# The squares of the keys as three bf16 parts, and a new order of a slot's work, in a gated cross attention

### Which function is being tuned?

```python
q = (hidden_states @ Wq + bq).reshape(b, s, NH, HD).transpose(0, 2, 1, 3)
k = (encoder_hidden_states @ Wk + bk).reshape(b, se, NKV, HD).transpose(0, 2, 1, 3)
v = (encoder_hidden_states @ Wv + bv).reshape(b, se, NKV, HD).transpose(0, 2, 1, 3)
k = jnp.repeat(k, GROUPS, axis=1)
v = jnp.repeat(v, GROUPS, axis=1)
q = _rmsnorm(q, qn_w)      # x * rsqrt(mean(x * x) + 1e-6) * w
k = _rmsnorm(k, kn_w)
scores = jnp.einsum('bhsd,bhed->bhse', q, k) * scale
scores = scores + attention_mask[:, None, :, :]
probs = jax.nn.softmax(scores.astype(jnp.float32), axis=-1).astype(q.dtype)
out = jnp.einsum('bhse,bhed->bhsd', probs, v)
return out.transpose(0, 2, 1, 3).reshape(b, s, NH * HD) @ Wo
```

### Which lines change?

The keys leave PSUM three times: as a bf16 square, as an f32 square and as keys. GpSimd subtracts the bf16 square from the f32 one, rounds the rest to bf16 (the second part) and subtracts again (the third part). TensorE sums the three parts by 36 bf16 products with a column that holds 1/128. In the loop the first keys of the next slot go directly behind the scores, six value products of the slot before go ahead of the spread of its sums, one between that and the transposes of the maxima, and five behind those; the sums of the squares come after all three thirds of the values, and the last third of the exponential after `deviations` and the last values. The output projection uses another bank of PSUM; the first level of the tree of maxima is cut in other pieces.

```diff
@@ -225,13 +225,15 @@
         bv = sp.sb("bv", [P, NKV])
         bvw = sp.sb("bvw", [P, NKV, P])
         qkn = sp.sb("qkn", [P, 3])
+        mean16 = sp.sb("mean16", [P, 1], BF16)
         eps = sp.sb("eps", [P, 1])
+        ksd = sp.sb("ksd", [P, KC])
         mt = sp.sb("mt", [P, KC, S])
         cx = sp.sb("cx", [P, 2, DC, SE])
         QT = sp.sb("QT", [P, NH, T])
         KT = sp.sb("KT", [P, SE])
-        ksq = sp.sb("ksq", [P, SE])
-        ksd = sp.sb("ksd", [P, KC])
+        ksq = sp.sb("ksq", [P, 2, BANK])
+        ksplit = sp.sb("ksplit", [P, 3, SE], BF16)
         krs = sp.sb("krs", [P, KC])
         V = sp.sb("V", [P, 2, KC, HD])
         sc = big[:, 0:KC * W].rearrange("p (c q) -> p c q", c=KC)
@@ -293,8 +294,26 @@
         @block.gpsimd
         def _(pool):
             pool.memset(eps[:, :], RMS_EPS).then_inc(set_up, 1)
-
+            pool.memset(mean16[:, :], 1.0 / HD).then_inc(set_up, 1)
+
+            def split_squares(s):
+
+                for m in range(NP):
+                    at, w = parts[ORDER[m]]
+                    k = NP * s + m
+                    part = slice(at, at + w)
+                    pool.wait_ge(ksq_done, k + 1)
+                    rest = ksq[:, k % 2, 0:w]
+                    pool.tensor_tensor(rest, rest, ksplit[:, 0, part], ALU.subtract).then_inc(split_own, 1)
+                    pool.wait_ge(split_own, 2 * k + 1)
+                    pool.tensor_copy(ksplit[:, 1, part], rest).then_inc(split_own, 1)
+                    pool.wait_ge(split_own, 2 * k + 2)
+                    pool.tensor_tensor(ksplit[:, 2, part], rest, ksplit[:, 1, part], ALU.subtract).then_inc(split_done, 1)
+
+            split_squares(0)
             for s in range(NSLOT):
+                if s + 1 < NSLOT:
+                    split_squares(s + 1)
                 pool.wait_ge(exp_done, 3 * (s + 1))
                 if s:
                     pool.wait_ge(sum_spread, s)
@@ -343,6 +362,8 @@
                         pe.wait_ge(q_done, 4 * NT)
                     elif i == 0:
                         pe.wait_ge(neg_done, s)
+                    elif i == 1:
+                        pe.wait_ge(wo_evac, sum(1 for at in PROJECTED if at < s - 1))
                     elif i == 2 and s >= 2:
                         pe.wait_ge(sum_copied, s - 1)
                     if s:
@@ -365,12 +386,16 @@
                 mm.then_inc(v_ready, 1)
 
             def square_sums(s):
-                pe.wait_ge(k_done, NP * (s + 1))
+                pe.wait_ge(split_done, NP * (s + 1))
                 if s:
                     pe.wait_ge(sub_done, 3 * s)
+                else:
+                    pe.wait_ge(set_up, 3)
                 for c in range(KC):
                     n = rows_of(c)
-                    mm = pe.matmul(MB[0:n, c:c + 1], ksq[:, c * P:c * P + n], ones[:, 0:1], start=True, stop=True)
+                    for i in range(3):
+                        mm = pe.matmul(MB[0:n, c:c + 1], ksplit[:, i, c * P:c * P + n], mean16[:, :],
+                                       start=(i == 0), stop=(i == 2))
                 mm.then_inc(ks_ready, 1)
 
             def scores(s):
@@ -414,17 +439,16 @@
 
             def spread_max(s):
                 pe.wait_ge(diag_done, s + 1)
-                pe.wait_ge(k_sd, s + 1)
-                pe.wait_ge(wo_evac, sum(1 for at in PROJECTED if at < s))
+                pe.wait_ge(k_rs, s + 1)
                 pe.matmul(MB[:, 0:W], ones[0:S, :], dg[:, :, :].rearrange("p h q -> p (h q)"),
                           start=True, stop=True).then_inc(neg_spread, 1)
 
             def project_out(s):
                 n = PROJECTED[s]
                 pe.wait_ge(o_evac, s)
-                pe.wait_ge(k_sd, s + 2)
+                pe.wait_ge(k_done, NP * (s + 2))
                 for h in range(NH):
-                    mm = pe.matmul(MB[:, 0:D], OT[:, h, n * P:(n + 1) * P], wo[:, h, :], start=(h == 0), stop=(h == NH - 1))
+                    mm = pe.matmul(bank[4][:, 0:D], OT[:, h, n * P:(n + 1) * P], wo[:, h, :], start=(h == 0), stop=(h == NH - 1))
                 mm.then_inc(wo_ready, 1)
 
             def project_last(groups):
@@ -459,20 +483,22 @@
                 scores(s)
                 if s == 0:
                     constant()
+                if s + 1 < NSLOT:
+                    project_keys(s + 1, (0,))
                 if s:
                     weigh(s - 1, range(THIRD))
+                    weigh(s - 1, range(THIRD, 6))
                     spread_sum(s - 1)
-                    weigh(s - 1, range(THIRD, KC))
+                    weigh(s - 1, range(6, 7))
                 turn_max(s)
-                if s + 1 < NSLOT:
-                    project_keys(s + 1, (0, 1))
+                if s:
+                    weigh(s - 1, range(7, KC))
                 spread_max(s)
                 if s + 1 < NSLOT:
-                    project_keys(s + 1, (2,))
-                    project_values(s + 1, 0)
-                    project_values(s + 1, 1)
+                    project_keys(s + 1, (1, 2))
+                    for j in range(3):
+                        project_values(s + 1, j)
                     square_sums(s + 1)
-                    project_values(s + 1, 2)
                 if s in PROJECTED:
                     project_out(s)
             pe.wait_ge(o_evac, NSLOT - 2)
@@ -532,9 +558,10 @@
                     invert_queries(n)
 
             def invert_keys(s):
-                dve.wait_ge(k_sd, s + 1)
+                dve.wait_ge(ks_ready, s + 1)
                 if s:
                     dve.wait_ge(s_evac, KC * s)
+                dve.wait_ge(k_sd, s + 1)
                 dve.reciprocal(krs[:, 0:KC - 1], ksd[:, 0:KC - 1])
                 dve.reciprocal(krs[0:KR, KC - 1:KC], ksd[0:KR, KC - 1:KC]).then_inc(k_rs, 1)
 
@@ -555,12 +582,13 @@
                 dve.wait_ge(s_evac, KC * (s + 1))
                 if s:
                     dve.wait_ge(max_turned, s)
-                dve.tensor_tensor(mxd[:, :, :], sc[:, 0:6, :], sc[:, 6:12, :], ALU.max).then_inc(tree_own, 1)
-                dve.wait_ge(tree_own, 3 * s + 1)
-                dve.tensor_tensor(mxd[:, 0:3, :], mxd[:, 0:3, :], mxd[:, 3:6, :], ALU.max).then_inc(tree_own, 1)
-                dve.wait_ge(tree_own, 3 * s + 2)
+                dve.tensor_tensor(mxd[:, :, :], sc[:, 0:3, :], sc[:, 3:6, :], ALU.max).then_inc(tree_own, 1)
+                for i in range(2):
+                    dve.wait_ge(tree_own, 4 * s + i + 1)
+                    dve.tensor_tensor(mxd[:, :, :], mxd[:, :, :], sc[:, 6 + 3 * i:9 + 3 * i, :], ALU.max).then_inc(tree_own, 1)
+                dve.wait_ge(tree_own, 4 * s + 3)
                 dve.tensor_tensor(mxc[:, :], mxd[:, 0, :], mxd[:, 1, :], ALU.max).then_inc(tree_own, 1)
-                dve.wait_ge(tree_own, 3 * s + 3)
+                dve.wait_ge(tree_own, 4 * s + 4)
                 dve.tensor_tensor(mxc[:, :], mxc[:, :], mxd[:, 2, :], ALU.max).then_inc(max_done, 1)
                 dve.wait_ge(max_turned, s + 1)
                 if s:
@@ -588,11 +616,11 @@
                 dve.wait_ge(sum_copied, s + 1)
                 if s:
                     dve.wait_ge(o_evac, s)
-                dve.reciprocal(rin[:, :], total[:, :]).then_inc(inverted, 1)
+                dve.reciprocal(total[:, :], total[:, :]).then_inc(inverted, 1)
                 dve.wait_ge(inverted, s + 1)
                 dve.wait_ge(pv_done, s + 1)
                 dve.tensor_tensor(OT[:, G * g:G * (g + 1), b * S:(b + 1) * S], OB[:, 0:W].rearrange("p (h q) -> p h q", h=G),
-                                  rin[:, :].rearrange("p (h q) -> p h q", h=G), ALU.mult).then_inc(o_evac, 1)
+                                  total[:, :].rearrange("p (h q) -> p h q", h=G), ALU.mult).then_inc(o_evac, 1)
 
             def result(i, at):
                 n, r = i, rows_in(i)
@@ -662,7 +690,11 @@
                 if s:
                     act.wait_ge(ks_ready, s)
                     act.wait_ge(s_ready, KC * s)
-                act.activation(ksq[:, at:at + w], bank[3 + i][:, 0:w], ACT.Square, bias=bk[:, g:g + 1])
+                act.activation(ksplit[:, 0, at:at + w], bank[3 + i][:, 0:w], ACT.Square, bias=bk[:, g:g + 1])
+                k = NP * s + m
+                if k >= 2:
+                    act.wait_ge(split_done, k - 1)
+                act.activation(ksq[:, k % 2, 0:w], bank[3 + i][:, 0:w], ACT.Square, bias=bk[:, g:g + 1]).then_inc(ksq_done, 1)
                 act.activation(KT[:, at:at + w], bank[3 + i][:, 0:w], ACT.Identity, bias=bk[:, g:g + 1]).then_inc(k_done, 1)
 
             def values(s, j):
@@ -679,9 +711,8 @@
                 act.wait_ge(ks_ready, s + 1)
                 if s:
                     act.wait_ge(k_rs, s)
-                act.activation(ksd[:, 0:KC - 1], MB[:, 0:KC - 1], ACT.Sqrt, bias=eps[:, :], scale=1.0 / HD)
-                act.activation(ksd[0:KR, KC - 1:KC], MB[0:KR, KC - 1:KC], ACT.Sqrt, bias=eps[0:KR, :],
-                               scale=1.0 / HD).then_inc(k_sd, 1)
```

(26 more changed lines are left out.)

### What did one profiled run look like?

One profiled execution on the slowest core, in us unless ns is written; L12 is line 12 of the kernel. 1 busy time (PEld: TensorE's weight loads), 2 busy tenths in 40 slices (PEclk: granted clock), 3 DMA queues, 4 the chain that ended last, 5 costly groups with the idle time before them and its releaser, 6 DMA issues. The chain is left out here.

```text
span 3122.8 us, 49540 instructions
## 1 busy us (share of the span) xinstructions
PE 2607.5 (83%) x19489; PEld 1664.1 (53%) x19489; DVE 2394.6 (77%) x3187; ACT 1710.3 (55%) x1821; POOL 1506.8 (48%) x659
## 2 busy tenths in 40 slices
PE   8999999999999997879947677676766776677689
PEld 3666666666666664667733444444444444444456
DVE  6566666566666664329989999999999999999642
ACT  4343334333443332113347888888888888888620
POOL 0123222232232222103326888788778888888710
PEclk9999999999999998889978999999899989998789
DMA  3000000000000000528867898888788878887520
GB/s 137 1 20 0 20 1 19 2 18 20 1 19 1 1 1 1 193 73 195 190 170 133 164 164 145 161 155 153 140 155 163 158 125 156 161 161 136 102 71 11
DMA packets 781416, 288.66 MB, mean 92 GB/s; under 512 B 714560, under 2 KB 762752, under 8 KB 780800
## 3 DMA queue, kind: packets, MB, share of 16 engines
q1 hardware_dynamic: 781184, 285.50, 44.6%
HBM read 94.87 MB, written 19.76 MB: 37 GB/s over the span
## 5 line engine op out<-in xcount | busy, mean ns | idle before, releaser
L1702 DVE CUSTOM_DVE_ANT_0 a_sc<-a_banks,all_sq 128x1536 f32<-128x1536 f32 (+1 forms) x800 | 1279.5, 1658 | 24.3 <-PE a_banks L1748 20.2
L1638 POOL TENSOR_SCALAR a_pt<-a_pp 128x3072 bf16<-128x3072 uint8 x400 | 1091.1, 2751 | 230.8 <-DMA a_pp<-a_pi 224.0
L1656 ACT ACTIVATE a_pi<-a_sc,a_nb 128x2888 uint8<-128x2888 f32 x400 | 1076.0, 2691 | 17.0 <-DMA a_pp<-a_pi 3.1
L1748 PE MATMUL a_banks<-all_area 128*128 128x512 f16 (+1 forms) x2304 | 635.8, 387 | 376.7 <-DVE a_mx L1702 342.4
L301 POOL TENSOR_TENSOR all_big<-all_big 128x2400 f32<-128x2400 f32 x32 | 168.5, 5265 | 871.0 <-ACT all_big L689 871.0
L1785 PEld LDWEIGHTS a_banks<-a_vb,a_pt 128*128 128x128 bf16 (+1 forms) x9216 | 368.1, 97 | 218.0 <-POOL a_pt L1638 43.8
L1748 PEld LDWEIGHTS a_banks<-all_area 128*128 128x128 f16 x2304 | 167.1, 99 | 559.5 <-DVE a_mx L1702 416.9
L1785 PE MATMUL a_banks<-a_vb,a_pt 128*128 128x16 bf16 (+1 forms) x9216 | 382.0, 171 | 29.4 <-POOL a_pt L1638 29.3
L386 PE MATMUL a_banks<-a_QT,a_KT 128*128 128x400 f32 (+1 forms) x768 | 281.9, 520 | 0.7
L400 PE MATMUL a_banks<-all_big,a_V 128*128 128x400 f32 (+1 forms) x768 | 278.7, 509 | 0.0
L548 DVE SCALAR_TENSOR_TENSOR all_big<-a_banks,a_krs,a_mt 128x400 f32<-128x400 f32 (+1 forms) x384 | 241.5, 633 | 45.3 <-PE a_banks L386 33.9
(11 more groups left out here) (253 smaller groups left out, 3011.5 us busy)
## 6 DMA issues: line engine op xcount, KB each, us to landing
a_cx<-in_ctxT SPq DMA_DIRECT2D x8, 1444.0 KB, 5.9
all_area<-k_split SPq DMA_DIRECT2D x64, 180.5 KB, 3.7
a_kl<-k_split SPq DMA_DIRECT2D x16, 722.0 KB, 6.7
k_split<-kv_kT SPq DMA_DIRECT2D x44, 256.0 KB, 3.6
all_area<-in_ctxT SPq DMA_DIRECT2D x20, 512.0 KB, 4.2
m_wi<-in_wi SPq DMA_DIRECT2D x8, 1024.0 KB, 6.8
m_wo<-in_wo SPq DMA_DIRECT2D x8, 1024.0 KB, 9.1
a_pp<-a_pi SPq DMA_TRANSPOSE x400, 3.7
```

The lines of the kernel that those rows point to most:

```text
L1638: pool.tensor_scalar(pt[:, g], pp[:, g].bitcast(U8).rearrange("p b (q s) -> p b s q", s=2), 1.0, 0.0, ALU.mult, ALU.add).then_inc(conv_don ...
L1656: act.activation(pi[:, g, 0:RK], sc[:, (NR * t + g) % NPAIR, :], ACT.Exp, bias=nb[:, t % 2:t % 2 + 1], scale=1.0, accum_out=sums[:, j % 3, ...
L1702: dve.tensor_tensor_reduce(sc[:, (NR * t + g) % NPAIR, UAT[s]:UAT[s] + w], flat[:, s * 3 * BANK:s * 3 * BANK + w], sq[:, column[t]:column[ ...
L1748: mm = pe.matmul(psum[:, b, 0:w], qb[:, par, g, qt * P:(qt + 1) * P], kb[:, par, at:at + w], start=True, stop=True)
```

### How fast was the old version?

| what | value |
|---|---|
| time, median of 3 (lowest, highest) | 3122.16 us (3117.82, 3123.39) |
| the profiled execution: its time, its span | 3124.51 us, 3122.8 us |
| TensorE products (PE), busy | 2607.5 us (83%) |
| TensorE weight loads (PEld), busy | 1664.1 us (53%) |
| VectorE (DVE), busy | 2394.6 us (77%) |
| ScalarE (ACT), busy | 1710.3 us (55%) |
| GpSimd (POOL), busy | 1506.8 us (48%) |
| granted TensorE clock, mean, as a share of the full one | 0.934 |

### Faster or slower?

New time over old: 1.0105, so slower.

The changed kernel took 3153.74 us (median of 4, 3152.69 to 3157.47) against 3121.38 us for the kernel before (median of 4: one more execution than in the table above), a ratio of 1.0105 with a 95% interval of 1.009 to 1.0119: about 32 us slower, where 42 us less had been forecast.

What follows compares the result with a forecast made beforehand. TensorE was taken to set the first attention's pace. Nearly 2.2 us a slot gained, less 0.8 taken back, gave 1.4 us over 31 slots, 42 us: 3080 us, 8 times in 10 between 3050 and 3112 us.

Steps and rivals of the forecast that it cites:

- What TensorE would be spared: First attention, per slot: work leaving TensorE and waits removed, together nearly 2.2 us.
- the square sums as bf16 products: TensorE's column sums of squares: 24 passes of about 2.75 us become 36 bf16 passes of about 1.7 us.
- a wait before them: TensorE's waiting before the column sums of the squares, some 0.3 us, counted among what leaves.
- a wait before the third score chunk: Scores' third chunk waited 0.79 us for ScalarE, still in the exponential's last third; moving that third last gains this.
- the slot before: First attention in the old kernel: TensorE sets the pace at about 32.6 us a slot, for 32 slots.
- What would come back from the splitting: GpSimd splits each part: three 512-column operations take 3 to 3.9 us; a wait of 0.1 to 1.1 us.
- The danger that the forecast named for a slower kernel: GpSimd's mixed f32/bf16 operations half as long again: TensorE waits over 3 us per slot, about 3160 us; slower 0.09.
- ScalarE's table load before the roots: The deviations may have their table load on the path, before the third score chunk; no separate size given.
- the length of GpSimd's sum: GpSimd's sum, 10.3 us, ends 14.4 to 15.7 us into the scores; TensorE wants it at 14.3.

### Why was the prediction wrong?

**The main cause.** The changed kernel is slower because GpSimd's sum of the exponentials and VectorE's tree of maxima now run at the same time, both with two inputs in SBUF, and take turns rather than run side by side. The order before kept them apart, but for some 0.3 us in five slots: the last third of the exponential ended just as the scores began, and GpSimd's sum ran while VectorE took scores out of PSUM, where neither held up the other (the sum took 10.3 us; a score chunk took 634 ns beside GpSimd's work and 634 ns without it). With the last third moved behind the last values, the sum starts about 4.4 us into the scores; its last three operations grew from 4.8 to 7.3 us on average, and TensorE, which sets the pace, stood idle 3.3 us before the product that spreads the sums, in nearly every slot without an output projection. With the tree replaced by one reduction that has a single input, everything else as in the change, the kernel took 3084.74 us; with the maxima taken over two chunks, and so almost no tree, 3038.64 us, against 3153.74 us for the change. So the meeting cost, by estimate, about 115 us, the difference of the last two. The estimate takes it that a tree which met nothing would cost TensorE nothing: it would take 5.4 us, as in the kernel before, and with the two-chunk maxima TensorE asks for them 7.1 us after the last scores are out of PSUM. No run had the whole tree without the meeting.

**What TensorE would be spared: the products right in kind, the waits misread, the clock left out.** The forecast took nearly 2.2 us a slot as what could go at most: 1.05 from the square sums as bf16 products, some 0.3 from a wait before them, and 0.79 from a wait before the third score chunk. The products gave more: the 36 bf16 ones hold TensorE for 1.07 us, from their start to that of the scores, where 1.7 had been reckoned, and the 24 f32 ones before took 2.75. The wait before them was 5.0 us in some 28 slots, 0.18 and not 0.3 us a slot. The 0.79 was idle time of the weight loads, not of the products, and it stood in 5 of 31 slots. It ended with ScalarE's copy of the values; the last third of the exponential, which the forecast blamed, was over at 830.49 us, before the scores began at 831.03. The scores of the kernel before and of the changed kernel, groups by shape, 200 to 1160 us:

```profile
L386 PE MATMUL a_banks<-a_QT,a_KT 128*128 128x400 f32 x616 | 222.7, 517 | 0.7
...
L386 PEld LDWEIGHTS a_banks<-a_QT,a_KT 128*128 128x128 f32 x616 | 118.8, 197 | 94.9 <-issue 12.1 <-ACT a_V L676 5.5
...
L411 PE MATMUL a_banks<-a_QT,a_KT 128*128 128x400 f32 x594 | 210.5, 507 | 0.0
...
L411 PEld LDWEIGHTS a_banks<-a_QT,a_KT 128*128 128x128 f32 x594 | 109.1, 189 | 85.7 <-ACT a_V L708 12.3 <-DVE all_big L575 5.4
```

The products waited 0.7 us in all before the change, so next to nothing of the 0.79 was to be had; the loads' wait for ScalarE even grew, from 5.5 to 12.3 us. With almost no tree a slot is 31.0 us. The forecast took the slot before as 32.6 us from one stretch of the timeline, but only 5 of the 26 slots without an output projection have that length; 19 have 33.7 or 33.8, and in each of these, and in none of the 5, the granted clock fell behind the f32 square sums (below). So about 2.7 us a slot were to be had, some 1.1 of them clock, which the forecast did not count: 82 us over the first attention (995.2 us with almost no tree, 1077.0 before), twice the 42 that it named.

**What would come back from the splitting: right.** Three operations of GpSimd on 512 columns took 1.17, 0.61 and 1.16 us, and TensorE waited 0.2 us for the last part before the square sums. Operations that mix f32 and bf16 took no longer than had been reckoned from f32 alone. The danger that the forecast named for a slower kernel, these operations being half as long again, did not come. ScalarE's table load before the roots began while TensorE still did the square sums and ended some 0.5 us after them; the weight loads of the third score chunk wait 0.56 us for what ScalarE does then, the products show no gap there.

**The step that failed: the length of GpSimd's sum.** The forecast had the sum end 14.4 to 15.7 us into the scores and TensorE ask for it at 14.3. The start was right, and so was the 14.3: TensorE was ready 14.6 us after the scores' start. But it took the sum as 10.3 us, its length in the old order, and moved it in time without asking what VectorE would be doing then. The sum took 13.4 us and ended 17.8 us into the scores, and TensorE waited 3.3 us for it. In the five slots with an output projection the sum falls before the tree and takes 10.3 us in the changed kernel too; TensorE does not wait for it, only 0.94 us for the maxima, because there the tree meets the splitting of the next keys. These slots did become shorter: 38.2 us against 40.4 to 42.6.

**What was not to be had by taking the third back.** With the last third of the exponential where it had been and all else as in the change, the kernel took 3154.59 us: the sum was undisturbed, but TensorE's products waited 2.7 us a slot for ScalarE before the third score chunk, and the tree now met the splitting of the next keys, which made TensorE wait 0.94 us for the maxima. So the new order needs the late third; it was the form of the tree that did not fit the two.

### What carries over to other kernels?

Before an operation of GpSimd or VectorE is moved in time, look up what the other of the two does at the new place. In this kernel a duration read from the old place did not hold where GpSimd's reads of SBUF met VectorE operations with two inputs in SBUF: the same additions took 1.03 us apart and 1.86 us together. In the trace, groups whose mean grew though their shape did not, with ends that alternate between the two engines, are the sign. A one-input form on VectorE can be the cheaper one then: here one that takes 3 us longer made the kernel 69 us faster.

### What did the hardware show that was not expected?

**The clock after the f32 square sums.** TensorE's clock has two levels here, and the granted clock is the mean over a stretch: 1.00 is 2.4 GHz throughout, 0.50 is 1.2 GHz. Windows of the kernel before (stretch and length; busy PE, PEld, DVE, ACT, POOL; granted clock as a share of 2.4 GHz; DMA): a stretch that ends with the square sums (472.62 to 475.29), what comes directly behind them, and the same place one slot later.

```profile
470.00:475.00 5.00, 4.82 (x44) 4.66 (x43) 5.00 (x3) 4.97 (x6) 0.00 (x0) 1.00 0.00 0
475.00:478.90 3.90, 3.90 (x21) 3.21 (x21) 0.85 (x4) 3.53 (x5) 1.98 (x1) 0.58 0.00 0
...
509.00:512.30 3.30, 3.30 (x19) 2.63 (x18) 0.38 (x1) 3.27 (x5) 1.64 (x1) 0.61 0.00 0
```

Directly after 24 f32 products of one column each the granted clock averaged 0.58 and 0.61, a stretch in part at 1.2 GHz, though TensorE was busy throughout; sixteen value products there took 3.65 us, in a slot without the fall 2.16. In the kernel with the two-chunk maxima, where 36 bf16 products of 1.07 us stand in their place, the clock stays at 1.00:

```profile
500.00:800.00 300.00, 297.32 (x1466) 181.70 (x1465) 169.92 (x205) 134.80 (x195) 168.93 (x121) 1.00 0.03 11
```

So part of what the change can bring is clock: of the slots before without an output projection, 19 with such a fall take 33.7 or 33.8 us, 5 without one 32.6. Which property of the products makes it fall was not tried. In the changed kernel the fall comes in 16 of these 26 slots, towards the end of the wait for the sum or up to 1.4 us after it (windows of the slot of the changed kernel whose sum ends at 864.69 us):

```profile
845.80:861.40 15.60, 15.60 (x77) 8.14 (x76) 12.87 (x16) 7.19 (x11) 9.96 (x3) 1.00 0.00 1
861.40:864.70 3.30, 0.06 (x1) 0.00 (x0) 3.23 (x3) 0.00 (x0) 3.22 (x3) 1.00 0.00 0
864.70:872.20 7.50, 7.25 (x19) 3.67 (x19) 3.10 (x4) 0.49 (x1) 3.43 (x3) 0.77 0.00 0
```

There the ten value products behind the maxima took 4.75 us, in slots without the fall 3.72; this slot is 35.8 us long, where those without it have 34.4. So a part of what the meeting cost is clock as well: TensorE's busy time in the first attention is 1012.6 us at a granted clock of 0.97, with almost no tree 982.3 us at 1.00.

**The reduction over chunks.** One tensor_reduce of 4800 elements that lie 1600 bytes apart in its inner direction took 8.32 us, against about 5.4 us for the undisturbed tree. That the distance of the elements makes the difference was not tried.
